# A decoder layer: a third buffer for the experts' squared rows, the last three tasks by row tile, new engine orders

**Profiler page.** How to read it: one execution, slowest core, us unless ns; L and a number is a source line. 1 busy time by engine, 2 the same in 40 slices (tenths; PEclk the granted TensorE clock), 3 DMA queues, 4 the chain that set the end, 5 groups by cost and what they waited for, 6 DMA issues and landing times.

```text
span 309.1 us, 5458 instructions
## 1 busy us (share of the span) xinstructions
PE 282.0 (91%) x1897; PEld 226.7 (73%) x1897; DVE 234.5 (76%) x600; ACT 151.6 (49%) x279; POOL 81.2 (26%) x110
## 2 busy tenths in 40 slices
PE   4998988989999799999999999999999999999770
PEld 4787776775757455574679788888898899989660
DVE  5988767787988487896498997788577477467975
ACT  3585425343654878849742354344344344434330
POOL 4023372003777944000000003445234241000000
PEclk9999999799879999999999999999999999999997
DMA  6952400000040131100000000221211000000022
GB/s 179 309 160 35 139 0 2 0 0 3 20 140 13 32 106 34 37 1 2 0 0 2 0 3 0 68 71 34 62 44 34 2 0 4 0 0 2 1 72 73
DMA packets 18868, 13.02 MB, mean 42 GB/s; under 512 B 3857, under 2 KB 18705, under 8 KB 18705
## 3 DMA queue, kind: packets, MB, share of 16 engines
q1 hardware_dynamic: 18832, 12.60, 14.0%
HBM read 11.54 MB, written 1.05 MB: 41 GB/s over the span
## 4 chain that ended last, share of the span: by engine, by line
PE 68%; DVE 21%; issue 4%; POOL 2%; ACT 2%; DMA 1%; SPq 0%; DVEq 0%; POOLq 0%; ACTq 0%
PE bank L1467 28%; PE bank L1772 20%; DVE mx L1285 4%; PE bank L1702 4%; PE bank L1673 3%; PE bank L1655 3%; PE bank L1486 3%; PE bank L1610 2%; DVE xr L1388 2%; DVE st L1038 2%; DVE xr L1069 2%; PE bank L1538 2%; PE bank L1741 1%; DVE mterm L1371 1%; DVE xr L1195 1%
## 5 line engine op out<-in xcount | busy, mean ns | idle before, releaser
L971 ACT ACTIVATE xtf<-bank 128x512 f32<-128x512 f32 x48 | 28.7, 599 | 78.1 <-PE bank L1467 78.1
L1371 DVE TENSOR_TENSOR mterm<-xtf 128x512 f32<-128x512 f32 x48 | 35.7, 745 | 35.9 <-ACT xtf L971 35.7
L1285 DVE TENSOR_REDUCE mx<-bank 128x2 f32<-128x512 f32 x64 | 39.7, 684 | 10.3 <-PE bank L1655 10.3
L1772 PE MATMUL bank<-weH,qt 128*128 128x256 f32 x192 | 38.7, 285 | 1.0 <-DVE qt L1376 0.7
L1376 DVE TENSOR_TENSOR qt<-mterm,qt 128x512 fp32r<-128x512 f32 x48 | 34.6, 720 | 1.7
L1772 PEld LDWEIGHTS bank<-weH,qt 128*128 128x128 f32 x192 | 31.4, 190 | 3.3 <-DVE qt L1376 1.8
L979 ACT ACTIVATE qt<-xtf 128x512 fp32r<-128x512 f32 x48 | 30.4, 633 | 1.5
L726 POOL CAST weH<-raw 128x512 fp32r<-128x512 f32 x12 | 9.2, 770 | 81.9 <-PE bank L1772 81.9
L1772 PE MATMUL bank<-weL,qt 128*128 128x256 f32 x96 | 27.1, 282 | 0.0
L1388 DVE SCALAR_TENSOR_TENSOR xr<-bank,comb,xr 128x256 f32<-128x256 f32 x64 | 26.6, 476 | 0.5 <-PE bank L1772 0.4
L951 ACT ACTIVATE pr<-bank 128x512 f32<-128x512 f32 x32 | 16.6, 612 | 6.3 <-PE bank L1673 6.1
(11 more groups left out here) (229 smaller groups left out, 679.6 us busy)
## 6 DMA issues: line engine op xcount, KB each, us to landing
raw<-in_L_ffn_w SPq DMA_DIRECT2D x48, 128.0 KB, 2.2
xr<-in_x SPq DMA_DIRECT2D x8, 128.0 KB, 3.1
mterm<-in_mask_Bx1xSxS_bk SPq DMA_DIRECT2D x1, 1024.0 KB, 6.8
out<-xr SPq DMA_DIRECT2D x4, 256.0 KB, 2.2
raw<-in_L_attn_Wqkv SPq DMA_DIRECT2D x3, 256.0 KB, 3.3
cx<-in_ctx SPq DMA_DIRECT2D x2, 256.0 KB, 6.1
raw<-in_L_xattn_Wk SPq DMA_DIRECT2D x2, 128.0 KB, 6.2
raw<-in_L_xattn_Wv SPq DMA_DIRECT2D x2, 128.0 KB, 6.7
```

Of the source, the lines that this page charges most:

```text
L971: act.activation(HID[:, n % 2, :], bank("h", n)[:, :], ACT.Relu).then_inc(s["act_emptied"], 1)
L1285: dve.tensor_reduce(m["mx"][:, i, first:first + 3:2, 0], bank("smax", j, i, n)[:, :].rearrange("p (h k) -> p h k", h=2), AX.X, ALU.max).th ...
L1371: chain(dve.tensor_tensor(HLOW[:, n % 2, :], HID[:, n % 2, :], HID[:, n % 2, :], ALU.mult))
L1772: ins = pe.matmul(y, {"H": HHI, "L": HLO}[x_][:, n % 2, i * P:(i + 1) * P], expert_weights(y_, u)[:, D:2 * D], start=(k == 0 and p == 0 an ...
```

**Old kernel.**

| what | us |
|---|---|
| time, median of 3 runs | 310.78 (310.46 to 311.13) |
| profiled execution, its own time | 310.91 |
| profiled execution, span of the core | 309.1 |
| TensorE matmuls busy (PE) | 282.0 (91%) |
| VectorE busy (DVE) | 234.5 (76%) |
| ScalarE busy (ACT) | 151.6 (49%) |
| GpSimd busy (POOL) | 81.2 (26%) |

**Task.**

```python
x = _layernorm(x + _L0_attn_ref(x, ...))                 # elu features, 16 heads of 16
x = _layernorm(x + _L0_xattn_ref(x, ctx, ctx, mask, ...)) # softmax(q k / 4) v, 16 heads
x = _layernorm(x + _L0_ffn_ref(x, ...))

# _L0_ffn_ref: 8 experts, of width 256 (4) and 512 (4), all computed for all rows
probs = sigmoid(xf @ router_w.T)
topw, sel = top_k(probs, 2)
combine = sum(topw / topw.sum() * onehot(sel))           # rows x experts
h = square(relu(einsum('td,edw->tew', xf, W1e)))
y = einsum('tew,ewd->ted', h, W2e)
out = einsum('ted,te->td', y, combine)
```

**Patch.** The hidden rows get a third buffer (HID, HHI, HLO, HLOW), in parts of tensors that the passes no longer use. The in-products run two tasks ahead, and three at the end. The last three tasks (the second batch, units 1 to 3 of the last expert) have their out-products after all in-products, row tile by row tile: `tail_rows` on TensorE, `last_rows` on VectorE. That expert's rows of the second batch lie in four banks, one for each row tile. The lead of the first batch in the task order (END_LEAD) is 7 instead of 6. In the first pass six dummy matmuls move and six are added, and VectorE's stages `csplit early` and `flag` come earlier; in the attention passes two groups of eight dummy matmuls are added, and the expert stages fall at other places of the lists.

```diff
-END_LEAD = 6
+END_LEAD = 7
+TAIL = 3
 FIRST_PE_ORDER = """
-q 0, kv 0 0, kv 0 1, kv 0 2, kv 0 3, warm 6, turn xnT 1, count, sum 0, context early, linear 0, kv 1 0, flag,
+q 0, warm 6, kv 0 0, kv 0 1, kv 0 2, kv 0 3, turn xnT 1, count, sum 0, context early, linear 0, kv 1 0, warm 6, flag,
 FIRST_DVE_ORDER = """
-enter 1, q 0, kv 0 0, kv 0 1, kv 0 2, kv 0 3, least, sum 0, split xnT 1, linear 0, csplit early, kv 1 0, flag,
+enter 1, q 0, kv 0 0, kv 0 1, kv 0 2, kv 0 3, least, sum 0, split xnT 1, csplit early, linear 0, flag, kv 1 0,
 PE_ORDER = """
-maxima 0 0, qturn 0 2, qturn 0 3, warm 6, maxima 0 1, maxima 0 2, q 1, sum 1, maxima 0 3, qturn2 0 0, qturn2 0 1,
+maxima 0 0, qturn 0 2, qturn 0 3, warm 6, warm 8, maxima 0 1, maxima 0 2, q 1, sum 1, maxima 0 3, qturn2 0 0,
...
-kturn 1 1, qturn2 1 2, qturn2 1 3, values 0 1 1, qturn 2 0, qturn 2 1, qturn 2 2, maxima 2 0, probs 1 0 0, norm 0 1,
+query 1, norm 0 0, kturn 1 1, qturn2 1 2, qturn2 1 3, values 0 1 1, qturn 2 0, qturn 2 1, qturn 2 2, maxima 2 0,
+warm 8, probs 1 0 0, norm 0 1, probs 1 0 1, values 1 0 0, maxima 2 1, qturn2 2 0, qturn 2 3, probs 1 1 0, maxima 2 2,
 ACT_ORDER = """
-norm 3 0, experts 1, norm 3 1, experts 4, turn oxT 1, experts 3, experts 3, experts 4, turn x2T 1, experts 2,
+norm 3 0, experts 1, norm 3 1, experts 5, turn oxT 1, experts 2, experts 3, experts 3, turn x2T 1, experts 3,
 DVE_ORDER = """
-shares 0 0, experts 2, shares 0 1, shares 0 2, shares 0 3, shares 0 4, norm 3 0, norm 3 1, experts 3, turn oxT 1,
-experts 2, project 1 0, project 1 1, experts 4, settle 1 0, settle 1 1, experts 4, turn x2T 1, experts 2, shares 1 0,
-shares 1 1, experts 4, shares 1 2, shares 1 3, shares 1 4"""
+shares 0 0, experts 2, shares 0 1, shares 0 2, norm 3 0, norm 3 1, shares 0 3, experts 3, turn oxT 1, shares 0 4,
+experts 1, project 1 0, project 1 1, experts 5, settle 1 0, settle 1 1, experts 4, turn x2T 1, experts 1, shares 1 0,
+shares 1 1, experts 5, shares 1 2, shares 1 3, shares 1 4"""
 def expert_stages():
-    out, finish = [("in", 0)], []
+    out, finish = [("in", 0), ("in", 1)], []
     for n, (u, b) in enumerate(TASKS):
-        out += [("in", n + 1)] if n + 1 < len(TASKS) else []
+        if n >= len(TASKS) - TAIL:
+            break
+        out += [("in", n + 2)]
+        out += [("in", n + 3)] if n + 3 == len(TASKS) - 1 else []
         out += [("out", n)] + finish[0:1]
...
-    return out + finish
+    return out + finish + [("tail",)] + [("last", part) for part in range(4)]
...
-    HHI = qtf[:, 0:1024].rearrange("p (r t) -> p r t", r=2)
+    mqf = m["mq"][1].rearrange("p i h k -> p (i h k)")
+    HHI = [qtf[:, 0:S], qtf[:, S:2 * S], mqf[:, 0:S]]
+    HLO = [qtf[:, 2 * S:3 * S], qtf[:, 3 * S:4 * S], mqf[:, S:2 * S]]
+    HLOW = [m["mterm"][:, 0:S], m["mterm"][:, S:2 * S], share[:, S:2 * S]]
+    HID = [m["xtf"][:, 0, 0, :], m["xtf"][:, 0, 1, :], share[:, 0:S]]
+    NHID = len(HID)
...
+    def y_bank(e, b, i):
+        if (e, b) == (E_ - 1, B - 1):
+            return banks[4 + i][:, 0:D]
+        t = NT * b + i
+        return banks[4 + t // 2][:, (t % 2) * D:(t % 2 + 1) * D]
...
-                    if n >= 2:
-                        act.wait_ge(s["y_step"], 2 * (n - 1))
+                    if n >= NHID:
+                        act.wait_ge(s["y_step"], 2 * (n - NHID + 1))
...
+                def last_rows(part):
+                    if part < 3:
+                        statistics(B - 1, lambda i: gather_rows(E_ - 1, B - 1, i), ([0, 1], [2], [3])[part], each=True)
+                    else:
+                        roots()
+                        apply_roots(m["xr"], m["xr"], B - 1, s["out_ready"])
...
+                    alone = (e, b) == (E_ - 1, B - 1)
                     for i in range(NT):
-                        if k == 0 and e:
+                        if k == 0 and alone:
+                            if i < 2:
+                                pe.wait_ge(s["y_emptied"], y_read[e, 0] + 2 * i + 2)
+                            else:
+                                pe.wait_ge(s["y_emptied"], y_read[e - 1, b] + 2 * i - 2)
+                        elif k == 0 and e:
                             pe.wait_ge(s["y_emptied"], y_read[e - 1, b] + 2 * (i // 2) + 2)
...
+                def tail_rows():
+                    n = len(TASKS) - 1
+                    for i in range(2):
+                        pe.wait_ge(s["h_split"], n)
+                        y_rows(n - 2, i)
+                        y_rows(n - 1, i)
+                    pe.wait_ge(s["h_split"], n + 1)
+                    for i in range(NT):
+                        if i >= 2:
+                            y_rows(n - 2, i)
+                            y_rows(n - 1, i)
+                        y_rows(n, i).then_inc(s["y_step"], 1)
```

More of the change, by code:

```diff
@@ L108 @@
 kv 1 2, keys 0 0, turn x1T 0, keys 0 1, query 0, kturn 0 0, kv 1 3, kturn 0 1, qturn 0 0, warm 6, qturn 0 1,
-maxima 0 0, qturn 0 2, qturn 0 3, warm 6, maxima 0 1, maxima 0 2, q 1, sum 1, maxima 0 3, qturn2 0 0, qturn2 0 1,
-linear 1, context 1 0, qturn2 0 2, qturn2 0 3, turn aoT 1, attended 1, probs 0 0 0, values 0 0 0, qturn 1 0,
-keys 1 0, qturn 1 1, qturn 1 2, qturn 1 3, maxima 1 0, kturn 1 0, probs 0 0 1, maxima 1 1, probs 0 1 0, turn x1T 1,
-values 0 0 1, maxima 1 2, qturn2 1 0, qturn2 1 1, keys 1 1, probs 0 1 1, values 0 1 0, maxima 1 3, query 1, norm 0 0,
@@ L118 @@
-qturn2 3 3, norm 2 0, values 2 1 0, probs 3 0 0, values 2 1 1, probs 3 0 1, values 3 0 0, norm 2 1, turn x2T 0,
-probs 3 1 0, values 3 0 1, route 0, experts 1, probs 3 1 1, values 3 1 0, experts 2, values 3 1 1, norm 3 0,
-norm 3 1, experts 3, turn oxT 1, experts 2, project 1, experts 6, experts 3, turn x2T 1, experts 1, route 1, experts 4"""
+maxima 0 0, qturn 0 2, qturn 0 3, warm 6, warm 8, maxima 0 1, maxima 0 2, q 1, sum 1, maxima 0 3, qturn2 0 0,
+qturn2 0 1, linear 1, context 1 0, qturn2 0 2, qturn2 0 3, turn aoT 1, attended 1, probs 0 0 0, values 0 0 0,
@@ new lines @@
+qturn 1 0, keys 1 0, qturn 1 1, qturn 1 2, qturn 1 3, maxima 1 0, kturn 1 0, probs 0 0 1, maxima 1 1, probs 0 1 0,
+turn x1T 1, values 0 0 1, maxima 1 2, qturn2 1 0, qturn2 1 1, keys 1 1, probs 0 1 1, values 0 1 0, maxima 1 3,
+query 1, norm 0 0, kturn 1 1, qturn2 1 2, qturn2 1 3, values 0 1 1, qturn 2 0, qturn 2 1, qturn 2 2, maxima 2 0,
+warm 8, probs 1 0 0, norm 0 1, probs 1 0 1, values 1 0 0, maxima 2 1, qturn2 2 0, qturn 2 3, probs 1 1 0, maxima 2 2,
+values 1 0 1, qturn2 2 1, probs 1 1 1, values 1 1 0, maxima 2 3, qturn 3 0, qturn2 2 2, qturn 3 1, values 1 1 1,
@@ new lines @@
+qturn2 2 3, qturn 3 2, norm 1 0, probs 2 0 0, maxima 3 0, probs 2 0 1, norm 1 1, qturn 3 3, qturn2 3 0, maxima 3 1,
+turn oxT 0, values 2 0 0, probs 2 1 0, values 2 0 1, maxima 3 2, probs 2 1 1, qturn2 3 1, maxima 3 3, project 0,
+qturn2 3 2, qturn2 3 3, norm 2 0, values 2 1 0, probs 3 0 0, values 2 1 1, probs 3 0 1, values 3 0 0, norm 2 1,
+turn x2T 0, probs 3 1 0, values 3 0 1, route 0, experts 1, probs 3 1 1, values 3 1 0, experts 2, values 3 1 1,
+norm 3 0, norm 3 1, experts 3, turn oxT 1, experts 2, project 1, experts 6, experts 3, turn x2T 1, experts 1,
@@ L121 @@
+route 1, experts 4"""
 ACT_ORDER = """
@@ L485, in emit @@
     qtf = m["qt"][0].rearrange("p a b -> p (a b)")
-    HHI = qtf[:, 0:1024].rearrange("p (r t) -> p r t", r=2)
-    HLO = qtf[:, 1024:2048].rearrange("p (r t) -> p r t", r=2)
-    HLOW = m["mterm"][:, 0:2 * S].rearrange("p (r t) -> p r t", r=2)
-    HID = m["xtf"][:, 0, :, :]
+    mqf = m["mq"][1].rearrange("p i h k -> p (i h k)")
[4 more added lines that the diff above has]
+    NHID = len(HID)
     RAW = m["tmp"]
@@ L967, in round_hidden @@
                     filled(act, "h", n)
-                    if n >= 2:
-                        act.wait_ge(s["h_split"], n - 1)
-                    act.activation(HID[:, n % 2, :], bank("h", n)[:, :], ACT.Relu).then_inc(s["act_emptied"], 1)
+                    if n >= NHID:
+                        act.wait_ge(s["h_split"], n - NHID + 1)
+                    elif n == NHID - 1:
+                        filled(act, "st", 2 if K == 2 else 2 * B - 1, 1, K - 1, 3)
+                    act.activation(HID[n % NHID], bank("h", n)[:, :], ACT.Relu).then_inc(s["act_emptied"], 1)
                     emptied(act, "h", n)
-                    if n >= 2:
-                        act.wait_ge(s["y_step"], 2 * (n - 1))
+                    if n >= NHID:
+                        act.wait_ge(s["y_step"], 2 * (n - NHID + 1))
+                    elif n == NHID - 1:
+                        filled(act, "qT2", 2 * B - 1, NT - 1)
                     else:
                         filled(act, "st", 2 if K == 2 else 2 * B - 1, 1, K - 1, 3)
-                    act.activation(HHI[:, n % 2, :], HID[:, n % 2, :], ACT.Square).then_inc(s["h_high"], 1)
+                    act.activation(HHI[n % NHID], HID[n % NHID], ACT.Square).then_inc(s["h_high"], 1)
                 def route(b):
@@ L1026, in chain, with statistics @@
                 dve.wait_ge(s["dve_step"], steps[0])
```

(50 more changed lines are left out.)

**Predicted.** TensorE was taken as the expert stage's bound, with VectorE alone setting the finish. Sum: 310.78 - 1.9 (waits) - 1.5 (end) - 0.5 (attention passes) = 306.9 us, range 304.2 to 309.8.

**Effect.** Faster: a run takes 0.63% less time than it did.

| | before | after |
|---|---|---|
| median of 20 runs | 311.12 us (309.93 to 315.87) | 309.56 us (307.20 to 311.31) |
| ratio to before | 1 | 0.9937 (95% interval 0.9919 to 0.9955) |
| profiled execution, its own time | 310.91 us | 309.70 us |
| span in the profile | 309.1 us | 307.9 us |
| mean granted clock in the profile | 0.976 | 0.969 |

A forecast was written before the change was run, and what follows sets the result against it.

The forecast's parts named there:

- the end of the expert stage: Last windows and the finish behind TensorE's last matmul: 1.9 us and 1.5 us to be saved.
- the attention passes: Query product of the second batch: 0.8 us credited for dummy matmuls keeping full clock, 0.3 us charged for them.
- TensorE's waits in the last 20 us: Windows at 289, 290 and 298 us: idle on result banks and squared rows, 1.9 of 2.19 us expected back.
- VectorE behind the last matmul: Aggregation ends 2.86 us after TensorE; row tile by row tile an estimated 1.35 us remains, 1.5 us saved.
- The first pass: Reordering of the first pass: taken as zero in the sum.
- The dummies for q 1: Two groups of eight dummy matmuls in the attention passes may keep full clock: 0.8 us credited, 0.3 us charged.
- strongest way to lose: Another half-clock stretch of some 6 us loses 3 us, tail returns only 1.5 us: 312.3 us; chance of slower 0.08.

**Why the forecast of 306.9 us was too low.**

The forecast was 3.4 us from the end of the expert stage and 0.5 us from the attention passes; measured were 1.56 us between the medians. The largest loss is a stretch of half TensorE clock in the expert stage, 1.45 us, which the sum put at nothing; half of what VectorE was to save at the end did not come, and the new orders of the first pass cost 0.7 us on the way.

**The end of the experts: right, and even a little small.** Two profiled executions whose clock was low in the same places, one of the kernel before with nothing but the new first-pass orders and dummies, and one of the whole change, differ by 3.7 us (spans 308.9 and 305.2 us), all of it behind route 1, the second batch's router product at 179 us. The split differs from the forecast:

- TensorE's waits in the last 20 us, for result banks and for its own hidden rows: 1.9 of 2.19 us were credited; in the profiles of before and after 2.19 us became 0.49 us, 1.7 us back.
- Not seen beforehand: TensorE waited 0.1 to 0.3 us at each of seven places between 190 and 240 us, beside the gathers of experts. An out-product that took 1.69 us takes 1.43 us with three buffers and two in-products ahead; 1.2 us in all behind route 1. At the four larger waits VectorE's low part had taken 0.98 to 1.10 us instead of 0.69 us. It still takes 0.98 us at such places with the change, without a wait of TensorE: the lead takes it up, VectorE is no faster. Windows that showed TensorE busy all the time hid this: from 194 to 195 us it is shown 98% busy, while its weight load waited 0.44 us.
- VectorE behind the last matmul: 1.5 us were credited, 0.74 us came (2.86 to 2.12 us). The estimate let VectorE wait for TensorE. It still scaled the first batch, and then needed 1.20 us for each row tile where TensorE gives one in 1.08 us. With that scaling cut to 4 of 256 columns, 1.74 us were left behind TensorE, so the row chain and not the scaling is the larger part.

**The first pass, its reordering taken as zero: it cost 0.7 us up to 40 us.** From the transposes of xnT 1 to those of x1T 0 (two blocks of eight on TensorE, at about 21 and 40 us) it is 18.60 to 18.61 us with the old orders and 19.29 to 19.30 us with the new ones, in every profile of either kind. About half arises in each of two places. With six dummy matmuls ahead of `kv 0`, VectorE's last step for that stage starts 1.19 us behind the start of xnT 1 instead of 0.84 us, and TensorE's `sum 0` waits 0.56 us for it. Then `flag` stands ahead of `kv 1 0` on VectorE, and TensorE waits 0.23 us for a bank that `kv 1 0` is to empty. The early `csplit` only trades places with `linear 0` ahead of that. No run takes the two apart, and none shows the 0.7 us at the end of the kernel: the kernel before with the new first-pass orders and dummies alone took 311.79 us against 311.56 us (ratio 0.9992, interval 0.9957 to 1.0028), and the change with the old orders and without these dummies took 308.79 us (ratio 0.9897, interval 0.9849 to 0.9946, where the whole change has 0.9937).

**The dummies for q 1 (the query product of the second batch), credited with 0.8 us and charged 0.3 us: neither shows.** q 1 ran at a low clock in three of five profiles with the dummies and in two of three without. A full clock there is worth twice the credit: first to last matmul start took 4.19 us at the low clock and 2.60 us at the full one, in two executions of the same kernel, and 1.5 of the 1.6 us were still there at the transposes of x1T 1, at about 85 us. In which executions they are paid, the dummies do not settle.

**The main cause of the miss is the clock.** The forecast named one more stretch at half clock as its strongest way to lose, and left it out of the sum; a part of the executions has it. The kernel with the change took 309.70 us with TensorE at half clock (0.50 of 2.4 GHz, so 1.2 GHz) right behind route 1, at 182.7 to 186.1 us, and 306.99 us in an execution without it. Between the start of route 1 and the last matmul the first needed 119.30 us and the second 117.85 us, 1.45 us less; two altered kernels that had the fall, one with the old orders and one with the first batch's scaling cut, needed 119.25 and 119.29 us. Most of the other 1.2 us is q 1 less a stretch at 133 us. The first profile closes the account: 1.7, 1.2 and 0.74 us gained, 0.7 and 1.45 us lost make 1.5 us, an estimate; from the transposes of xnT 1 to the last aggregate it is 282.53 us before and 281.08 us after, 1.45 us less.

Of the 20 runs seven took 307.2 to 308.6 us, all at a mean clock of 0.974 or 0.975, and the other thirteen 308.8 us or more, at 0.960 to 0.971, eleven of them at 0.968 to 0.971. A stretch as long as the one behind route 1 lowers the mean of a 308 us span by 0.0055, an estimate, which is the step between the two groups; where the runs without a profile had theirs is not shown. The kernel before has several mean clocks too, 0.961 to 0.982, and its median of 20 runs lies 0.3 us above the 310.78 us that the forecast started from. So 306.9 us was the time of a lucky execution, below the fastest of the 20, forecast as the usual one: the step that failed is the sum's silence on this stretch, which it left to the strongest way to lose.

What the engine did before that fall is the second router product, 16 matmuls of 8 columns, and a gap of 0.12 us. Of four profiles with the new expert part and no dummies in route 1 three had the fall there and one had not; the two with the old part, in other executions, did not have it, so that the change brings it is not shown. With three wide dummy matmuls inside route 1 two profiles did not have it, and needed 118.18 and 118.20 us from route 1 to the last matmul with 0.7 us more work in route 1. But the unaltered change has shown one without it as well: that the thin stretch is what brings it stays open. With the old first-pass orders and the dummies in route 1 together the kernel took 308.26 us, against 309.38 us of the unaltered change beside it, with intervals that overlap.

The Trainium skill, page "TensorE: Matmul & The Clock Gate", Part 1, says that the gate of the activity monitor passes either half or all of the clock pulses and nothing between. The traces agree: windows that lie wholly inside a stretch show 0.50 or 1.00.

**What to carry to other kernels.**

Where one engine is the bound and its busy time is whole, compare the length of equal steps: 1.69 us where 1.43 us is the rule is a wait, though the window shows it 98% busy; here a further buffer and a longer lead of the in-products took it back, together. Before crediting an engine's wait at the end, list what else that engine still has to do there, in order. And forecast a time for the clock that most executions get, not for the best one; to value a change, look for two profiles whose clock was low at the same places.

**What was not expected of the hardware.**

The same program got its low clock at different places from execution to execution: at 56, 84 to 90 and 183 us in one, at 81 to 88 and 132 to 136 us in another, with 307.9 and 305.2 us of span. One stretch behind route 1 cost 1.45 us, one at q 1 1.6 us.

VectorE's squaring of 128 x 512 took 0.69 us in the tail and 1.10 us at 192.35 us, while GpSimd was splitting weights in that stretch, in the profile of the kernel before with the new first-pass orders alone; the subtraction behind it took 0.98 us there. In that profile, those of before and after and the second one of the change, the squarings and subtractions of the expert stage took either 0.67 to 0.70 us or 0.89 to 1.12 us. All the longer ones lay beside work of GpSimd, though some that did so were no longer than the rest. The four larger of TensorE's small waits stood behind such long subtractions.
